# First-layer attention: values as 32-column weights in four column groups, and the result turned back on TensorE

**Profile.** The page is one execution under the profiler, slowest core; times in us unless marked ns, Lnnn a source line. Parts: engine busy times, 40 slices in busy tenths (PEclk is TensorE's granted clock), DMA queues, the critical chain, the costliest instruction groups (busy, mean ns, idle before and its releaser), DMA issues.

```text
span 1118.8 us, 24415 instructions
## 1 busy us (share of the span) xinstructions
PE 1007.5 (90%) x6840; PEld 891.8 (80%) x6841; DVE 641.7 (57%) x1874; ACT 461.0 (41%) x1088; POOL 310.0 (28%) x523
## 2 busy tenths in 40 slices
PE   4999999999999964999999999958999999929995
PEld 3788888888888854999999999837888888827774
DVE  2667777777777643333323333136899989745552
ACT  1344444444444412444454444413444434306663
POOL 3111212212221131222222223110133323235774
PEclk9999999999999956999999999979999999758998
DMA  6112211123111004110111101021122221032331
GB/s 189 51 51 77 93 59 59 59 70 102 64 59 50 11 24 113 39 33 30 38 34 38 33 29 32 5 78 34 50 68 68 68 65 59 20 91 80 101 104 37
DMA packets 57099, 66.10 MB, mean 59 GB/s; under 512 B 12894, under 2 KB 50903, under 8 KB 57056
## 3 DMA queue, kind: packets, MB, share of 16 engines
q1 hardware_dynamic: 48176, 46.77, 14.3%
q0 software_dynamic: 6816, 16.86, 4.2%
q10 hardware_dynamic: 2064, 1.98, 0.6%
HBM read 45.69 MB, written 21.72 MB: 60 GB/s over the span
## 4 chain that ended last, share of the span: by engine, by line
PE 71%; DVE 14%; issue 7%; POOL 2%; ACT 2%; DMA 1%; DVEq 1%; ACTq 1%; SPq 0%; POOLq 0%
PE ps L947 16%; PE ps L958 15%; PE ps L778 10%; PE ps L755 7%; PE ps L724 5%; PE ps L764 4%; PE ps L736 2%; DVE scratch L1062 2%; PE ps L797 2%; PE ps L739 2%; DVE scratch L1058 2%; DVE scratch L1034 2%; PE ps L822 2%; PE ps L933 1%; PE ps L810 1%
## 5 line engine op out<-in xcount | busy, mean ns | idle before, releaser
L947 PEld LDWEIGHTS ps<-scratch 128*128 128x128 f32 x1560 | 186.4, 195 | 17.3 <-issue 8.2
L947 PE MATMUL ps<-scratch 128*128 128x128 f32 x1560 | 193.3, 280 | 3.9 <-ACT scratch L663 3.0
L778 PEld LDWEIGHTS ps<-scratch 77*128 77x128 f32 x1536 | 189.0, 197 | 6.0 <-DVE scratch L1076 1.6
L778 PE MATMUL ps<-scratch 77*128 77x17 f32 (+1 forms) x1536 | 185.1, 267 | 1.0 <-DVE scratch L1076 0.5
L958 PE MATMUL ps<-w2sb,scratch 128*128 x780 | 185.0, 384 | 0.5 <-ACT scratch L671 0.5
L958 PEld LDWEIGHTS ps<-w2sb,scratch 128*128 128x128 f32 x780 | 142.2, 190 | 22.6 <-issue 1.8
L671 ACT ACTIVATE scratch<-ps,b1T 128x128 f32<-128x128 f32 x390 | 109.4, 379 | 115.7 <-PE ps L958 115.5
L420 POOL TENSOR_TENSOR scratch<-scratch,eps 128x1 f32<-128x1 f32 (+1 forms) x142 | 26.6, 187 | 415.9 <-DVE scratch L1014 143.2
L755 PE MATMUL ps<-scratch 128*128 128x308 f32 x384 | 124.9, 450 | 8.4 <-DVE scratch L1034 6.0
L552 ACT ACTIVATE scratch<-ps 77x512 f32<-77x512 f32 x192 | 103.5, 589 | 48.8 <-PE ps L764 47.7
L1318 DVE TENSOR_SCALAR scratch<-scratch 128x256 f32<-128x256 f32 x78 | 32.3, 414 | 152.2 <-PE ps L933 139.4
(11 more groups left out here) (141 smaller groups left out, 1301.5 us busy)
## 6 DMA issues: line engine op xcount, KB each, us to landing
scratch<-slot_rows SPq DMA_DIRECT2D x78, 129.0 KB, 2.1
w1sb<-in_L_ffn_w_dram SPq DMA_DIRECT2D x16, 512.0 KB, 4.4
w2sb<-in_L_ffn_w_dram SPq DMA_DIRECT2D x16, 512.0 KB, 5.2
xres<-in_x_dram SPq DMA_DIRECT2D x16, 256.0 KB, 5.0
xres<-x_between_layers SPq DMA_DIRECT2D x16, 256.0 KB, 2.7
scratch<-in_ctx_dram SPq DMA_DIRECT2D x32, 77.0 KB
w1sb<-in_L_ffn_W_dram SPq DMA_DIRECT2D x16, 128.0 KB, 2.1
w2sb<-in_L_ffn_W_dram SPq DMA_DIRECT2D x16, 128.0 KB, 2.1
```

Source lines behind the costliest of these rows:

```text
L778: ins = pe.matmul(ps[:, 6, h * (d + 1):(h + 1) * (d + 1)], pt_sb[g][:, k, :], vaug[:, h * (d + 1):(h + 1) * (d + 1)], start=True, stop=True)
L947: ins = pe.matmul(ps[:, 2 * r + n // 4, (n % 4) * P:(n % 4 + 1) * P], w1_tile[:, k, n * P:(n + 1) * P], f_xT[:, k, :], start=(k == 0), sto ...
```

**Old kernel.**

- median of 3 runs: 1123.42 us (1117.48 to 1124.66)
- profiled execution, span: 1118.8 us, 24415 instructions
- TensorE busy, whole span: 1007.5 us (90%), 6840 matmul records
- VectorE busy, whole span: 641.7 us (57%)
- ScalarE busy, whole span: 461.0 us (41%)
- 25 to 225 us (inside the first layer's attention), TensorE / VectorE / ScalarE busy: 195.09 / 141.81 / 85.49 us
- granted TensorE clock from 25 to 225 us: 0.99 of full speed

**Task.**

```python
qry = (attend_from @ w_q + b_q).reshape(B, S, H, d)
kv = attend_to @ w_kv + b_kv
key, val = jnp.split(kv, 2, axis=-1)          # each (B, 77, 16 heads, 16)
logits = jnp.einsum('bshd,bzhd->bhsz', qry, key) - mask
attn = jax.nn.softmax(logits, axis=-1)
out = jnp.einsum('bhsz,bzhd->bshd', attn, val).reshape(B, S, F)
return out @ w_out + b_out
...
x = x + jnp.tanh(g_xattn[0]) * _L0_xattn_ref(_layernorm(x, axis=-1), ctx_1024, ...)
```

**Patch.** The probabilities (77 x 128, turned) were the weights and the values (77 x 17) the moving operand, with rows of the result on the partitions. Now, in the first layer, a head's values are the weights, padded to 32 columns with ones, the probabilities are the moving operand, and the product (32 x 128) goes to one of four 32-partition groups of PSUM, four heads to one 128 x 128 block. ScalarE copies the four blocks of a row tile to SBUF (into the place of `xhat`), TensorE turns them back with four transposes into the same bank, and `normalise` reads them there with 32 columns for each head. `normalise(b, 1)` moves behind the first softmax unit of the next batch on VectorE. The second layer computes as before.

```diff
+VW = 32
...
+        avT = xhat.rearrange('p j (g q) -> p (j g) q', q=P)
...
 (GpSimd, use_v)
-                    pool.tensor_copy(vaug, vnext).then_inc(A["v_done", L], 1)
+                    if L == 0:
+                        pool.tensor_copy(vaug.rearrange("p (h e) -> p h e", e=VW)[:, :, 0:17],
+                                         vnext.rearrange("p (h e) -> p h e", e=17)).then_inc(A["v_done", 0], 1)
+                    else:
+                        pool.tensor_copy(vaug[:, 0:8 * 33], vnext[:, 0:8 * 33]).then_inc(A["v_done", 1], 1)
...
 (ScalarE)
+                def avT_evac(b, j):
+                    act.wait_ge(A["av_ps", L], U * b + 2 * j + 2)
+                    wait(act, A["tv_ps", L], TPB * b + j)
+                    act.activation(avT.rearrange("p a b -> p (a b)"), ps[:, 6, :], ACT.Copy).then_inc(A["avT_sb", L], 1)
...
                     exp_unit(b, 3)
+                    avT_evac(b, 0)
                     if nxt:
                         q_evac(b + 1)
...
                     pt_evac(b, 3)
                     if nxt:
                         exp_unit(b + 1, 0)
+                    avT_evac(b, 1)
...
 (TensorE, weigh_v)
-                            h = (u % 2) * 8 + g * HG + k if L == 0 else g * HG + k
-                            ins = pe.matmul(ps[:, 6, h * (d + 1):(h + 1) * (d + 1)], pt_sb[g][:, k, :],
-                                            vaug[:, h * (d + 1):(h + 1) * (d + 1)], start=True, stop=True)
+                            if L == 0:
+                                hg = (u % 2) * 2 + g
+                                ins = pe.matmul(ps[32 * k:32 * k + 32, 6, hg * P:(hg + 1) * P],
+                                                vaug[:, (hg * HG + k) * VW:(hg * HG + k + 1) * VW], pt_sb[g][:, k, :],
+                                                start=True, stop=True)
+                            else:
+                                h = g * HG + k
+                                ins = pe.matmul(ps[:, 6, h * (d + 1):(h + 1) * (d + 1)], pt_sb[g][:, k, :],
+                                                vaug[:, h * (d + 1):(h + 1) * (d + 1)], start=True, stop=True)
                     ins.then_inc(A["av_ps", L], 1)
+
+                def turn_av(b, j):
+                    pe.wait_ge(A["avT_sb", L], TPB * b + j + 1)
+                    for hg in range(4):
+                        ins = pe.transpose(ps[:, 6, hg * P:(hg + 1) * P], avT[:, hg, :], ident[:])
+                    ins.then_inc(A["tv_ps", L], 1)
...
                     turn_p(b, 0)
+                    if past:
+                        turn_av(b - 1, 1)
                     scores(b, 2)
...
                     weigh_v(b, 1)
                     if nxt:
                         project_q(b + 1)
+                    turn_av(b, 0)
                     turn_p(b, 2)
...
 (VectorE, prep_apply, normalise, batch0)
                     wait(dve, A["xT_ps", L], b)
+                    if L == 0 and since(b, 2):
+                        dve.wait_ge(A["tv_ps", 0], TPB * (b - 1))
...
-                    dve.wait_ge(A["av_ps", L], U * b + (2 * j + 2 if L == 0 else j + 1))
-                    av = ps[:, 6, 0:H * (d + 1)].rearrange("p (h e) -> p h e", h=H)
+                    if L == 0:
+                        dve.wait_ge(A["tv_ps", 0], TPB * b + j + 1)
+                    else:
+                        dve.wait_ge(A["av_ps", 1], U * b + j + 1)
+                    av = ps[:, 6, 0:H * vw].rearrange("p (h e) -> p h e", h=H)
...
                     softmax_unit(b, 1)
+                    if past:
+                        normalise(b - 1, 1)
                     softmax_unit(b, 2)
...
                         row_apply(b - 1)
-                    normalise(b, 1)
```

More of the change, by code:

```diff
@@ L147, in flamingo_kernel @@
         token_f, token_i = sb("token_f", [P, 1]), sb("token_i", [P, RING], I32)
-        SCRATCH = 7184
+        SCRATCH = 7184 + 16 * (VW - 17)
         scratch = sb("scratch", [P, SCRATCH])
@@ L170, in flamingo_kernel @@
          r_x, r_st, r_mv, r_veps, r_rstd, lg, is_top, slot_of, tmax, tmax2, slot_f
-         ) = carve([P, TPB, D], [P, NC, S], [Z, D], [P, NC, Z], [P, NC, S], [P, NC, 8 * Z], [Z, 16 * 17], [Z, 16 * 17],
+         ) = carve([P, TPB, D], [P, NC, S], [Z, D], [P, NC, Z], [P, NC, S], [P, NC, 8 * Z], [Z, 16 * VW], [Z, 16 * 17],
                    [P, 2, GZ], [P, 2, GZ], [Z, HG, P], [Z, HG, P], [P, D], [P, NC, P],
@@ L212, in flamingo_kernel @@
                       "prep_chain", "sm_chain", "xT_ps", "xT_sb", "cT_ps", "cT_sb", "q_ps", "q_sb", "kv_ps", "kbd_done",
-                      "v_evac", "v_done", "mask_done", "s_ps", "sub_done", "exp_done", "pt_ps", "pt_sb", "av_ps", "attn_done", "at_ps", "at_sb",
+                      "v_evac", "v_done", "mask_done", "s_ps", "sub_done", "exp_done", "pt_ps", "pt_sb", "av_ps", "avT_sb", "tv_ps", "attn_done", "at_ps", "at_sb",
                       "wo_ps", "res_done", "bo_done"):
-                if L == 0 and n.startswith("mask") or L == 1 and n in ("at_ps", "at_sb", "wo_ps", "bo_done"):
+                if L == 0 and n.startswith("mask") or L == 1 and n in ("avT_sb", "tv_ps", "at_ps", "at_sb", "wo_ps", "bo_done"):
                     continue
@@ L912, in _ @@
                     loop(pe, NB, batch0, head=3)
+                    turn_av(NB - 1, 1)
                     turn_attn(NB - 1, 1)
@@ L1000, in _ @@
                 hm = headmask[L]
+                vw = VW if L == 0 else d + 1
                 def row(t):
@@ L1179, in _ @@
                     dve.memset(b2_rows[1], 0.0).then_inc(bias_zeroed, 1)
+                if L == 0:
+                    dve.memset(vaug, 1.0).then_inc(vaug_ones, 1)
                 dve.memset(vnext, 1.0).then_inc(vaug_ones, 1)
-                dve.wait_ge(vaug_ones, L + 1)
+                dve.wait_ge(vaug_ones, L + 2)
                 if L == 0:
@@ L1255, in _ @@
                     loop(dve, NB, batch0, unroll=2, head=2)
+                    normalise(NB - 1, 1)
                     residual(NB - 1, 1)
```

**After the run.** The kernel now needs 3.3% more time.

The changed kernel takes 1157.27 us (median of four runs, 1154.22 to 1158.35) against 1122.82 us (median of four runs too, the three above and one more): 1.0328 times the time before, 95% interval 1.0308 to 1.0348, so 34.5 us slower. The forecast was 1140 us, and its sum +17 us.

What follows compares the result with a forecast made beforehand. TensorE was taken to set the pace in the first layer's attention (busy 195.09 of 200 us), with VectorE's lengthened chain making it wait: net +1.1 us a batch, +15 us over 14 batches, +2 at the end, 1140 us, range 1118 to 1160.

Steps and rivals of the forecast that it cites:

- The column groups overlap half, a product of eight heads saves 0.8 us: First layer's attention, TensorE: with half the matmuls overlapped, a 1.90 us unit saves about 0.8 us, 3.2 us a batch.
- a case without any overlap: First layer's attention: if column groups do not overlap at all, the loop is about 2.3 us longer, +35 us, 1158 us.
- The exponential of a batch's last unit, a copy of 0.60 us and four transposes of 0.64 us now stand in a row before normalising: First layer's attention, batch end: normalising on VectorE starts at 276.04, 1.8 us later; VectorE's wait before the key matrix was 0.53.
- The net is +1.1 us a batch, +17 us in all: First layer's attention: wait 1.3, later second normalising 0.5, quicker product 0.7 back; +15 us over 14 batches, +2 at stage's end.
- Of each batch, 1.3 us turn into a TensorE wait, and a wait costs its own length: TensorE before the next scores: 1.8 us delay less 0.5 us VectorE slack becomes a 1.3 us wait for the key matrix.
- the column-group products: Experiments' rival for the half clock on TensorE: products occupy it too little; kernel before with added wait 1157 us; no chance given.

**Why the kernel is slower, and the prediction missed by half.**

The changed kernel took 1157.27 us against 1122.82 us (+34.5 us), where 1140 us (+17 us) was forecast. The main cause of the loss is TensorE's granted clock: in each steady batch of the first layer's attention TensorE now waits 2.86 us for the next batch's key matrix (which VectorE writes and the next scores need), its clock falls to half, 1.2 GHz, and the work behind the wait runs at that rate. This is 2.88 of the 3.74 us that a batch grew (27.31 us against 24.43 us when the wait was filled with unused matmuls and the clock stayed at 1.00). The other 0.86 us are what the change costs a batch at full clock, the longer chain above all.

- *The column groups overlap half, a product of eight heads saves 0.8 us.* Too low: 1.74 us became 0.57 us, a saving of 1.17 us. At full clock four score matmul records of 308 moving columns take 1.14 us, 0.93 ns a column; by that rate 16 records of 128 columns one after the other would take 1.9 us (an estimate), 3.3 times the 0.57 us measured. The prediction also named a case without any overlap, at 1158 us; the measured time agrees with that number by accident, since the groups overlap well. The Trainium skill, "TensorE: Matmul & The Clock Gate", section "Part 3: Packing small matmuls — row/col tiling", says that outputs in different 32-partition groups let matmuls run at the same time, with 2.38 times measured for three groups. This trace agrees, with the estimated factor of 3.3 for four groups; the 1.74 us of before are of another form of matmul, so 1.74 / 0.57 is not such a factor.
- *The exponential of a batch's last unit, a copy of 0.60 us and four transposes of 0.64 us now stand in a row before normalising, 1.8 us later than before, while VectorE had 0.5 us to spare before the key matrix.* Right. The reciprocal waits 1.98 us where it waited 0.17 us, the copy took 0.58 and the turn 0.66 us, and VectorE's spare 0.53 us is gone. With the row statistics and the routing moved ahead of normalising, into this wait, the kernel took 1108.88 us, and a batch 22.87 us, with TensorE's work unchanged and the clock at 1.00.
- *The net is +1.1 us a batch, +17 us in all.* Nearly right for a full clock: with the wait filled a batch took 24.43 - 23.57 = 0.86 us more than before, and the kernel 12.4 us (1133.52 against 1121.13 us). Its parts were not measured one by one.
- *Of each batch, 1.3 us turn into a TensorE wait, and a wait costs its own length.* This is the step that failed. The prediction put the work behind the wait at full clock, without a reason: its price for the clock was nothing, and the runs showed 2.88 us a batch. The wait was longer, too, since the quicker product brought TensorE to it earlier: it was 2.86 us, and 1.33 us were left of it when VectorE's order had hidden the chain. Behind it four score matmuls took 2.42 us instead of 1.30, and eight turns 1.91 instead of 1.04. VectorE waits for just these results, 2.37 us for the scores and 1.20 us for the projection behind them, so the half clock went straight into the time. The Trainium skill's page "TensorE: Matmul & The Clock Gate" names two levels of the clock, half and full, and tells of kernels in which idle gaps bring the lower one ("HAM oscillation — how this bites in real kernels"); the rows here show both levels, 0.50 and 1.00, and the fall behind the wait.
- *Is it the wait, or the column-group products?* When the kernel before, with its old product, was made to wait 2.48 us at the same place by extra reductions on VectorE, its clock fell to half as well (0.54 on average over the 2 us behind the wait), and it took 1171.42 us in a single run. So the wait is enough. With the changed kernel's own products and a wait of only 1.33 us the clock stayed full, so the products are not. How long the clock then stays low differed (about 6.8 us in the changed kernel's steady batches, 3.4 us there), and the price with it (2.88 us, and an estimated 1.4 us); the difference in length was not explained.

**What to carry to other kernels.**

When an engine that sets the pace is made faster, look for the loop that sets the pace next, and count the new steps on it: here a copy, behind an exponential in ScalarE's program order, and a turn back on TensorE made VectorE wait 1.8 us longer, which the work saved on TensorE did not pay for. Price a new TensorE wait by the granted clock behind it too: here the work that followed ran at half rate. The repair can be an order: here independent work of VectorE moved into the new wait took the same change from 3.3% slower to 1.0% faster than before (a ratio of 0.9897, 0.9875 to 0.9919).

**What the runs showed of the hardware beyond that.**

Added work made the kernel faster: 12 unused matmuls in each batch (24 records, 2.94 us) took the time from 1157.27 to 1133.52 us, since they stand where TensorE waited and the clock stayed full. In the first layer's attention of these kernels the clock fell inside or just behind every TensorE wait of 2.11 to 2.89 us in front of the scores (25 batches of two kernels), and stayed full with every one of 1.72 us or less.
